# The second normalisation and the four recurrences of a two-layer image kernel are joined into one block, and each recurrence starts from lines that are still in SBUF

## What was changed

The factors of the second normalisation and all four recurrences become one block, `scans`, with the same steps and the same operations in them. There are two line buffers, `lines[0]` and `lines[1]`, which change roles: what is the input buffer of one way is the output buffer of another, so that up, right and left find the last groups of the way before them in their input buffer. Up and left begin once the preceding way's last states are there. Right begins once `hand_on` has copied the last columns of up's laid groups within SBUF, and its second group is loaded once all stores of up have landed. The taps and biases of all ways are loaded once, on ScalarE's DMA queue, and the clearing of the output buffers' partitions 32 to 63 is gone. The diff, cut to what decides the order (the removed functions are those printed above):

```diff
+        x1_stats = keep("x1_stats", [PP, B, G * NP, 6])
+        g112_sb = keep("g112_sb", [PP, PP])
...
-            x1_stats = until_scan("x1_stats", [PP, B, G * NP, 6])
-            g112_sb = until_scan("g112_sb", [PP, PP])
...
-            combine_stats(nc, sem, x1_stats, g112_sb, gn1_scale, gn1_bias)
-        steps_sems = [[sem(f"{name}{b}") for b in range(B)] for name in ("conv_done", "low_done", "rough_ready", "hi_ready",
-                                                                  "state_done", "lo_ready")]
-        scan(nc, sem, steps_sems, "down", down_w, down_b, x1_scan, d_rows, gn1_scale, gn1_bias)
-        scan(nc, sem, steps_sems, "up", down_w, down_b, d_rows, u_cols, None, None)
-        scan(nc, sem, steps_sems, "right", right_w, right_b, u_cols, r_cols, None, None)
-        scan(nc, sem, steps_sems, "left", left_w, left_b, r_cols, l_rows, None, None)
+        scans(nc, sem, ((down_w, down_b), (right_w, right_b), (left_w, left_b)), x1_stats, g112_sb,
+              x1_scan, d_rows, u_cols, r_cols, l_rows)
         final_sum(nc, sem, x1_scan, l_rows, out)
...
+    TAPS_OF = {"down": 0, "up": 0, "right": 1, "left": 2}
+    IN = {"down": 0, "up": 1, "right": 1, "left": 0}
+    LOADS = {"down": 4, "up": 2, "right": 1, "left": 1}
+    STORES = {"down": 1, "up": 2, "right": 1, "left": 4}
+    KEPT = {"down": (0, 0), "up": (1, 1), "right": (1, 0), "left": (1, 1)}
...
+        lines = [sb(f"lines{n}", [PP, 2, T * B * LP]) for n in range(2)]
+        skipped = sb("skipped", [PP, B, LP])
...
+        def arriving(way, s):
+            return lines[IN[way]][:, s if way == "down" else 1 - s]
+        def leaving(way, s):
+            return lines[1 - IN[way]][:, s]
+        def landed(way, g, s):
+            return 8 * LOADS[way] * (g - s) + 16 * LOADS[way] * (1 - KEPT[way][s])
+        def line(way, s, k, b, kept=False):
+            if way == "down":
+                return arriving(way, s).rearrange("p (b t n) -> p b t n", b=B, t=T)[:, b, k]
             if way == "right":
-                return u_in[:, s].rearrange("p (b n t) -> p b n t", b=B, t=T)[:, b, :, k]
-            if way == "down":
-                return u_in[:, s].rearrange("p (b t n) -> p b t n", b=B, t=T)[:, b, k]
+                return arriving(way, s).rearrange("p (b n t) -> p b n t", b=B, t=T)[:, b, :, k]
...
+            if kept and way == "up":
+                back = T * s + k
+                if back == 2 * T - 1:
+                    return skipped[:, b]
+                if back:
+                    s, at = (back + 1) // T, T - 1 - (back + 1) % T
+            return arriving(way, s).rearrange("p (t b n) -> p t b n", b=B, t=T)[:, at, b]
...
+        def state(way, s, k, b):
+            if way in laid:
                 return ring[:, RING - 1 - k % RING, b]
-            return o_t[:, s].rearrange("p (t b n) -> p t b n", b=B, t=T)[:, k % T, b]
+            return leaving(way, s).rearrange("p (t b n) -> p t b n", b=B, t=T)[:, k % T, b]
...
+                def first_columns():
+                    return arriving("right", 0).rearrange("p (b h t) -> p b h t", b=B, t=T)
+                def hand_on(s):
+                    all_laid("up", G - 2 + s)
+                    rest = leaving("up", s).rearrange("p (b c h t) -> p b c h t", b=B, c=W // T, t=T)
+                    for b in range(B):
+                        sp.dma_start(first_columns()[:, b, NP * (1 - s):NP * (2 - s)].rearrange("p h t -> p (h t)"),
+                                     rest[:, b, 0].rearrange("p h t -> p (h t)")).then_inc(first_right, 16)
+                for s in range(2):
+                    sp.wait_ge(between_clear, s + 1)
+                    load_down(s, s)
+                with sp.Fori(1, G // 2) as i:
                     for s in range(2):
-                        reload(2 * i + s, s)
-                        store(2 * i + s - 2, s)
+                        consumed("down", 2 * i + s)
+                        load_down(2 * i + s, s)
+                        store_rows("down", d_rows, 2 * i + s - 2, s)
                 for s in range(2):
-                    reload(G - 2 + s, s, last=s == 1)
-                    store(G - 4 + s, s)
+                    store_rows("down", d_rows, G - 2 + s, s)
                 for s in range(2):
-                    store(G - 2 + s, s)
+                    sp.wait_ge(stored["down"][s], 16 * (G // 2 - 1))
+                sp.dma_start(skipped[:].rearrange("p b n -> p (b n)"),
+                             one(d_rows, G - 3)[:, :, T - 1].rearrange("g p b n -> (g p) (b n)")).then_inc(skipped_in, 16)
+                every_store("down")
                 for s in range(2):
-                    sp.wait_ge(stored[s], 16 * STORES * (G // 2))
+                    consumed("up", 2 + s)
+                    load_up(2 + s, s)
+                    all_laid("up", s)
+                    store_up(s, s)
+                with sp.Fori(2, G // 2 - 1) as i:
+                    for s in range(2):
+                        consumed("up", 2 * i + s)
+                        load_up(2 * i + s, s)
+                        all_laid("up", 2 * i + s - 2)
+                        store_up(2 * i + s - 2, s)
+                for s in range(2):
+                    consumed("up", G - 2 + s)
+                    load_up(G - 2 + s, s, last=s == 1)
+                    all_laid("up", G - 4 + s)
+                    store_up(G - 4 + s, s)
+                for b in range(B):
+                    sp.wait_ge(rough_ready[b], states0("up") + T * (G - 1))
+                for s in range(2):
+                    sp.wait_ge(stored["up"][s], 16 * STORES["up"] * (G // 2 - 1))
+                sp.dma_start(first_columns()[:, :, 2 * NP:], one(u_cols, 0)[:, :, :, 2 * NP:].rearrange("g p b h t -> (g p) b h t")
+                             ).then_inc(first_right, 16)
+                for s in range(2):
+                    hand_on(s)
+                    store_up(G - 2 + s, s)
+                every_store("up")
+                load_right(1, 1)
+                with sp.Fori(1, G // 2) as i:
+                    for s in range(2):
+                        consumed("right", 2 * i + s)
+                        load_right(2 * i + s, s)
+                        store_rows("right", r_cols, 2 * i + s - 2, s)
+                for s in range(2):
+                    store_rows("right", r_cols, G - 2 + s, s)
+                every_store("right")
+                with sp.Fori(1, G // 2) as i:
+                    for s in range(2):
+                        consumed("left", 2 * i + s)
+                        load_left(2 * i + s, s)
+                        store_left(2 * i + s - 2, s)
+                for s in range(2):
+                    store_left(G - 2 + s, s)
+                every_store("left")
...
+                pe.wait_ge(mean_ready, 1)
+                nc.tensor.matmul(gn_ps[:, 0, 0:B], g112_sb[:], mean[:], start=True, stop=True).then_inc(group_mean, 1)
+                pe.wait_ge(var_ready, 1)
+                nc.tensor.matmul(gn_ps[:, 1, 0:B], g112_sb[:], var[:], start=True, stop=True).then_inc(group_var, 1)
+                pe.wait_ge(taps_ready, 2)
+                for way in WAYS:
+                    steps(way, 0, 1)
+                    with pe.Fori(1, G // 2) as i:
+                        steps(way, 2 * i, 0)
...
                 nc.vector.memset(w_sb[:], 0.0)
-                nc.vector.memset(b_sb[:], 0.0)
+                nc.vector.memset(b_sb[:], 0.0).then_inc(taps_clear, 1)
+                for b in range(B):
...
+                nc.vector.memset(lo[:].bitcast(F32), 0.0).then_inc(edges_clear, 1)
...
+                nc.vector.scalar_tensor_tensor(gn1_bias[:], gm[:], -1.0, gn1_scale[:], ALU.mult, ALU.mult).then_inc(scale_ready, 1)
+                v.wait_ge(params, 16 * NSETS * (2 * K + 2))
                 nc.vector.tensor_copy(w_hi[:], w_sb[:]).then_inc(taps_ready, 1)
                 v.wait_ge(taps_ready, 1)
                 nc.vector.tensor_tensor(w_lo[:], w_sb[:], w_hi[:], ALU.subtract).then_inc(taps_ready, 1)
...
+                def arrived(way, g, s, k, kept):
+                    if way == "down":
                         if k % 2 == 0:
                             v.wait_ge(normed, T * g + k + 2)
+                    elif kept and KEPT[way][s]:
+                        if way == "up" and s == 1 and k == T - 1:
+                            v.wait_ge(skipped_in, 16)
                     elif k == 0:
-                        v.wait_ge(loaded[s], 8 * LOADS * (g - s) + 16 * LOADS)
-                def room(g, s, k):
-                    if relaid:
+                        v.wait_ge(loaded[way][s], landed(way, g, s))
...
+                def room(way, g, s, k, kept):
+                    if way in laid:
                         if k % LEAD == 0:
-                            v.wait_ge(laid, (T // LEAD) * g + k // LEAD - 1)
+                            v.wait_ge(laid[way], (T // LEAD) * g + k // LEAD - 1)
                     elif k == 0:
```

(173 more changed lines are left out.)

280 lines of the change are left out of this document (114 added, 166 removed).

## What the kernel has to compute

```python
def step(w, b):
    def f(carry, inp):
        nxt = inp + _conv1d(carry, w, b)
        return (nxt, nxt)
    return f
xs = jnp.moveaxis(x, 2, 0)
d0 = xs[0]
_, d_rest = jax.lax.scan(step(down_w, down_b), d0, xs[1:])
D = jnp.concatenate([d0[None], d_rest], 0)
seq = jnp.concatenate([D[Hh - 3::-1], D[Hh - 1:Hh]], 0)
u0 = D[Hh - 1]
_, u_rest = jax.lax.scan(step(down_w, down_b), u0, seq)
U = jnp.concatenate([u0[None], u_rest], 0)[::-1]
ws = jnp.moveaxis(jnp.moveaxis(U, 0, 2), 3, 0)
r0 = ws[0]
_, r_rest = jax.lax.scan(step(right_w, right_b), r0, ws[1:])
R = jnp.concatenate([r0[None], r_rest], 0)
l0 = R[Ww - 1]
_, l_rest = jax.lax.scan(step(left_w, left_b), l0, R[Ww - 2::-1])
L = jnp.concatenate([l0[None], l_rest], 0)[::-1]
```

## The kernel as it stood

| what | us |
|---|---|
| median of 3 runs | 10971.82 (10962.13 to 10974.5) |
| the profiled execution's time | 10969.64 |
| its span in the profile | 10967.6 |
| u_cols<-up_o_t, issue to landing, median of 64 | 14.7 |
| right_u_in<-u_cols, issue to landing, median of 32 | 16.8 |
| d_rows<-down_o_t, issue to landing, median of 32 | 29.6 |
| x_scan to down_u_in, issue to landing, median of 128 transfers of 768 KB | 17.1 |

### Profiler output for the unedited kernel

The page is one execution under the profiler, slowest core; times in us unless marked ns, Lnnn a source line. Parts: engine busy times, 40 slices in busy tenths (PEclk is TensorE's granted clock), DMA queues, the critical chain, the costliest instruction groups (busy, mean ns, idle before and its releaser), DMA issues. The chain is left out here.

```text
span 10967.6 us, 213297 instructions
## 1 busy us (share of the span) xinstructions
PE 9458.1 (86%) x72742; PEld 9064.4 (83%) x72742; DVE 8150.0 (74%) x16260; ACT 6288.6 (57%) x11049; POOL 2852.5 (26%) x4106
## 2 busy tenths in 40 slices
PE   0799999999999998989969997999799997999200
PEld 0799999999999997767759997999799997999200
DVE  7777777777777776878867776777699996777333
ACT  0577777767777774434446666999733335666200
POOL 0000000000000000000046665666466664666100
PEclk9999999999999998999989998999899998999655
DMA  8566666666666666989968886777666666787899
GB/s 357 119 132 130 132 132 129 133 119 133 131 130 134 132 131 135 260 221 257 249 127 199 199 200 164 214 205 206 174 195 213 213 201 171 193 198 195 312 432 409
DMA packets 727620, 2115.87 MB, mean 193 GB/s; under 512 B 57872, under 2 KB 632048, under 8 KB 636064
## 3 DMA queue, kind: packets, MB, share of 16 engines
q1 hardware_dynamic: 623712, 1913.29, 68.7%
q10 hardware_dynamic: 103808, 201.34, 5.8%
HBM read 1359.44 MB, written 754.97 MB: 193 GB/s over the span
## 5 line engine op out<-in xcount | busy, mean ns | idle before, releaser
L476 PE MATMUL conv_ps<-tap_high,x_high 128*128 128x432 f32 (+2 forms) x6144 | 1879.8, 306 | 43.7 <-DVE x_edge L552 29.7
L476 PE MATMUL conv_ps<-tap_low,x_high 128*128 128x432 f32 (+2 forms) x6144 | 1907.2, 310 | 0.0
L476 PE MATMUL conv_ps<-tap_high,x_low 128*128 128x432 f32 (+2 forms) x6144 | 1906.9, 310 | 0.0
L1221 POOL MEMSET down_u_in<- 32x8192 f32 x2 | 13.8, 6918 | 5199.8 <-POOLq L948 5199.8
L356 ACT ACTIVATE x_high<-raw,negmean 128x512 fp32r<-128x512 f32 x1024 | 1216.6, 1248 | 60.5 <-DMA raw_edge<-x 48.9
L548 DVE SCALAR_TENSOR_TENSOR x_low<-raw,negmean,x_high 128x512 fp32r<-128x512 f32 x1024 | 1148.1, 1151 | 120.3 <-ACT x_high L356 120.3
L476 PEld LDWEIGHTS conv_ps<-tap_high,x_high 128*128 128x128 f32 x6144 | 1161.9, 189 | 65.2 <-DVE x_edge L552 31.3
L476 PEld LDWEIGHTS conv_ps<-tap_low,x_high 128*128 128x128 f32 x6144 | 1163.0, 189 | 20.8 <-issue 0.2
L476 PEld LDWEIGHTS conv_ps<-tap_high,x_low 128*128 128x128 f32 x6144 | 1165.5, 190 | 17.3
L393 ACT COPY qk<-conv_ps 128x288 f32<-128x288 f32 x1024 | 414.4, 405 | 965.6 <-PE conv_ps L482 964.3
L563 DVE TENSOR_TENSOR qk<-conv_ps,qk 128x192 f32<-128x192 f32 x1024 | 366.9, 358 | 807.7 <-ACT vt L394 796.0
(11 more groups left out here) (191 smaller groups left out, 25423.2 us busy)
## 6 DMA issues: line engine op xcount, KB each, us to landing
raw<-x SPq DMA_DIRECT2D x764, 256.0 KB, 5.5
d_rows<-down_o_t SPq DMA_DIRECT2D x32, 3584.0 KB, 29.6
u_cols<-up_o_t SPq DMA_DIRECT2D x64, 1792.0 KB, 14.7
right_u_in<-u_cols SPq DMA_DIRECT2D x32, 3584.0 KB, 16.8
r_cols<-right_o_t SPq DMA_DIRECT2D x32, 3584.0 KB, 24.5
left_u_in<-r_cols SPq DMA_DIRECT2D x32, 3584.0 KB, 16.7
up_u_in<-d_rows SPq DMA_DIRECT2D x31, 3360.0 KB, 15.6
xs<-x SPq DMA_DIRECT2D x24, 4096.0 KB, 13.9
```

The source lines that it names most:

```text
L476: nc.tensor.matmul(bank(dy, side, lo - side, hi - side), xs[at], ws[taps], start=fresh[side], stop=False, skip_group_check=True)
L1221: nc.gpsimd.memset(u_in[32:64, s], 0.0).then_inc(between_clear, 1)
```

## Timing with the edit

Change in run time: -1.7%.

The changed kernel takes 10777.22 us (median of 4 runs, 10768.42 to 10798.21) where the kernel before takes 10971.39 us in the same comparison. The ratio is 0.9827, with a 95% interval of 0.981 to 0.9844: 194 us are gone. The profiled execution of the changed kernel took 10768.42 us, with a span of 10766.6 us, which is 201 us under the span before.

What follows compares the result with a forecast made beforehand. TensorE was taken to set the pace in the recurrences, with its idle gaps between them on the path. Gains 55 + 54 + 56 + 51 = 216, less 3, give 213 us: 10971.8 - 213 = 10759 us, 8 in 10 between 10735 and 10795.

Steps and rivals of the forecast that it cites:

- front term: Before down's first step: loads wait only for GpSimd's first clearing, so steps start at about 5544, not 5595; 51 us gone.
- The steps stay as they are: Inside each way: TensorE sets the pace and its steps are unchanged, so about the same time as before.
- the shared buffers or the longer program: Every recurrence step: 0.15 us more, 307 us over 2048 steps, giving 11066 us; slower by over 0.2% had chance 0.03.
- Up and left start from SBUF: Gaps before up and left: start about 1 us after the last state; 55 and 54 us gone.
- Right waits for the laying and a small copy: Gap before right: about 5 us of ScalarE's laying plus 3 us copy; 64 becomes 8, 56 us gone.
- The second group's load: In right, loaded after up's last stores: up to 5 us may come back; 3 us taken off the sum.

## Afterwards

### Why the prediction was right, and where its front term missed

**The main cause.** The time fell because the idle time of TensorE between the four recurrences went away: 177.4 us from the end of one way's last state to the next way's first copy before, about 8.2 us after. With the same single block but all first groups read back from HBM after the stores, the kernel took 10866.3 us instead of 10777.2 us and the three waits were 31.0, 39.0 and 30.6 us. So of the 169.2 us at the boundaries 92.5 us are the round trip through HBM (before up and left a store of about 13 us, then a load of about 18 us) and 76.7 us are what each block did anew. Ahead of up the trace has 19.1 us of clearing and 5.7 us of issuing taps in that place; the two were not removed one at a time. A further 25.9 us came off ahead of the first recurrence. 169.2 + 25.9 = 195.1 us of the 201.2 us by which the two profiled executions differ; of the rest, 2.9 us lie ahead of the block. The medians differ by 194.2 us.

**The steps stay as they are.** This step held. TensorE is busy for 1092.55 of 1093 us in the way down after the change, at a granted clock of 1.00, as it was for 1095.27 of 1097 us before. The ways up, 1132.5 us before and 1132.3 us after, and right, 1103.7 and 1105.8 us, show no such price as the forecast feared for the shared buffers or the longer program: 0.15 us more per step would have been 77 us in each way, 307 us in all.

**Up and left start from SBUF.** Forecast were 55 and 54 us less, with about 1 us left of each gap. From the last state's end to the next way's first copy 0.1 us is left, where it was 56.1 and 56.0 us. From first copy to first copy the stretches that hold these boundaries became 58.5 and 53.8 us shorter, in sum 112.3 us for 109 us.

**Right waits for the laying and a small copy.** Forecast was a gap of 8 us instead of 64, about 5 us for the laying and 3 us for the copy; it was 8.19 us, with 5.6 us of ScalarE's laying in it and 2.5 us from the last copy's issue to right's first step. The stretch became 57.3 us shorter, for a forecast of 56 us. The second group's load, allowed for with 3 us, cost nothing: VectorE waited for no load in the 90 us after right's first copy, though that load was issued only at 7816.87, when up's last stores had landed. The 3 us were an allowance for a wait that didn't come.

**The front: the term that was mis-sized.** Forecast were 51 us less, with the first step at about 5544 as soon as the first group of lines was there. The lines were in fact there (normalised from 5544.84), as forecast, but the first copy came at 5566.58 and the front became only 25.9 us shorter. The forecast took the taps out of the sum because they got a queue of their own. What it missed is that a queue of its own is no way past the load: the taps issued before the line loads landed in 1.7 us, those issued after in 37 to 39 us, and the last of them, for a way that starts 3.3 ms later, held the first step for 20 us. With down's second group loaded only after the taps the front took 36.5 us instead of 57.7 us (10755.0 us in all); with the taps put on the loads' own queue behind them it took 60.3 us (10780.8 us in all). The limit is what the DMA engines had been given before, not which queue the taps stand in: the DMA share (1 when all 16 DMA engines are busy) was 1.02 from 5516 to 5560. The kernel before had shown the same already: its first lines were there at 5572.94, its taps only at 5594.54, 21.6 us later.

The Trainium skill says on the page "DMA: Bandwidth & Descriptors", section "Issuing engines are not separate DMA queues", that transfers started by different engines run on the same 16 DMA engines and interleave there. The traces agree that the taps got no engines of their own by it: 57.7 us of front with a queue of their own and 60.3 us without it.

The same section of the Trainium skill adds that issuing from several engines saves only the time to issue. Here even the issue was held up: ScalarE's last five tap transfers took 17.38 us to issue.

The median came 18 us above the forecast of 10759 us, inside the range of 10735 to 10795 us. The front's 25 us too few explain more than that; on the other side lie the 3 us for right's second group, 3 us at up and left and 1 us at right. That the time still fell within the range is owed to its width of 60 us and not to the account of the front, which had half of that term wrong.

**What stays open.** The way down took 1093 to 1097 us in three of the kernels (before, changed, and with round trips) and 1104 us in the two with a reordered front (down's second group behind the taps, and the taps behind the loads), with TensorE busy throughout and the clock at 1.00. The runs don't say whether this belongs to those kernels or to those executions. So what it is worth in the whole time to load down's second group after the taps stays open too: the profiled execution of that kernel took 10769.18 us and that of the changed kernel 10768.42 us, while the medians are 10755.0 and 10777.2 us. Untried is a kernel in which down waits for its own taps alone; these landed in 1.7 us.

### What to carry to other kernels

When stages hand data through HBM, look at the time from the last result of one to the first of the next: it is a store, a load, and whatever the new stage clears and loads anew, and it lies wholly on the path if the stages are serial chains. The round trip and the repeated set-up can be removed apart from each other, and here they were worth 93 us and 77 us. Issue what the first step needs before the bulk loads, which took 21 us off the front here. To keep what later stages need out of the count that the first step waits on suggests itself as well, but no run here tried it. A second queue did not put the small transfers ahead of the bytes that the DMA engines already had.

### What the runs showed of the hardware that was not expected

Issuing a transfer can itself block the issuing engine. ScalarE issued its first 31 transfers, 18 of them after the first line load had been issued, in about 0.5 us each; then its last five took 17.38 us (6.88 us with half the loads), and that held back its own arithmetic: the square root came at 5543.36, and VectorE sat idle for 16.27 us until then. With the taps on the sync engine's queue, five of them took 21.20 us to issue, in the sync queue's timeline of that kernel:

```profile
5517.74 2.28 SPq L1102 DMA_DIRECT2D taps<-down_w  x5
...
5523.31 21.20 SPq L1102 DMA_DIRECT2D taps<-right_w  x5
```

An idle boundary also costs a little beyond itself. The clock of 1.00 is the mean of a whole way and hides its first microseconds. Before the change, when TensorE resumed after the 56 us ahead of up, the granted clock was at its lower level, 0.50, from 6748 to 6753, and at 1.00 from 6754 on. VectorE began the tenth of its states of up (those of both images counted) 13.7 us after the first copy, against 12.6 us in the changed kernel, where TensorE goes on almost at once and the clock stays at 1.00 over the boundary; for left it is 14.2 and 12.3 us. The gap of 8 us that is left ahead of right costs the same: there too the clock was 0.50 when TensorE resumed, and stayed so until 7808, and the tenth state began 14.9 us after the first copy, for 14.2 us before the change. The lengths of the whole ways differ by 2 to 3 us in either direction, so this does not stand out in the whole time.
